# An eight-core gated cross-attention stack: half loads, zero products in TensorE's first steps, new orders

**Profiler page.** One profiled execution on the slowest core, in us unless ns is written; L12 is line 12 of the kernel. 1 busy time (PEld: TensorE's weight loads), 2 busy tenths in 40 slices (PEclk: granted clock), 3 DMA queues, 4 the chain that ended last, 5 costly groups with the idle time before them and its releaser, 6 DMA issues.

```text
span 132.0 us, 3914 instructions; the slowest of 8 cores (130.3 to 132.0 us)
## 1 busy us (share of the span) xinstructions
PE 118.8 (90%) x1485; PEld 90.1 (68%) x1485; DVE 95.2 (72%) x217; ACT 87.1 (66%) x185; POOL 90.9 (69%) x139
## 2 busy tenths in 40 slices
PE   6729998999989999699987999999999999999960
PEld 2204566978767789588976888887866866768740
DVE  0066899986599475489876989889966977596830
ACT  3136877797536887656267777568598988398820
POOL 8736578169998799986482754944167389699592
PEclk9965799999999999999999999999999999999998
DMA  3988999218200185200510063000000000001111
GB/s 75 192 249 264 282 335 329 104 41 234 90 5 0 8 224 156 91 5 0 174 69 0 0 190 150 20 7 0 0 0 5 2 2 5 0 9 31 35 35 40
DMA packets 6398, 11.41 MB, mean 86 GB/s; under 512 B 992, under 2 KB 2424, under 8 KB 6380
## 3 DMA queue, kind: packets, MB, share of 16 engines
q1 hardware_dynamic: 6380, 11.16, 28.8%
HBM read 10.70 MB, written 0.46 MB: 85 GB/s over the span
## 4 chain that ended last, share of the span: by engine, by line
PE 59%; POOL 13%; DVE 10%; issue 7%; ACT 7%; POOLq 1%; ACTq 0%; DVEq 0%
PE path_ps L382 21%; PE quad L382 20%; PE quad L444 6%; PE quad L636 4%; DVE mx L1217 4%; POOL ln_rs L1493 2%; PE quad L617 2%; POOL p_lo L1504 2%; PE path_ps L465 2%; POOL ln_sh L1496 1%; PE quad L512 1%; PE quad L641 1%; DVE ln_st L1189 1%; ACT p_hi L903 1%; POOL xres L1575 1%
## 5 line engine op out<-in xcount | busy, mean ns | idle before, releaser
L1575 POOL TENSOR_TENSOR xres<-xres,lin 112x256 f32<-112x256 f32 x32 | 27.0, 845 | 8.3 <-ACT lin L971 6.8
L971 ACT ACTIVATE lin<-quad,cgS 112x256 f32<-112x256 f32 x32 | 13.4, 473 | 5.8 <-PE quad L382 5.7
L1504 POOL TENSOR_TENSOR p_lo<-pT,p_hi 125x896 f16<-125x896 f32 (+1 forms) x8 | 11.6, 1461 | 4.2 <-ACT p_hi L903 4.2
L875 ACT ACTIVATE xn<-xres,ln_sh,ln_rs 112x255 f32<-112x255 f32 (+1 forms) x16 | 9.6, 598 | 5.9 <-POOL ln_sh L1496 5.8
L382 PE MATMUL quad<-wexs_hi,xT_hi 128*112 128x512 f16 x32 | 12.4, 387 | 0.0
L382 PE MATMUL quad<-wexs_hi,xT_lo 128*112 128x512 f16 x32 | 12.1, 379 | 0.0
L382 PE MATMUL quad<-wexs_lo,xT_hi 128*112 128x512 f16 x32 | 12.1, 379 | 0.0
L1490 POOL TENSOR_SCALAR ln_ve<-ln_mv 112x1 f32<-112x1 f32 x16 | 4.7, 291 | 9.5 <-DVE ln_mv L1192 8.7
L1299 DVE TENSOR_REDUCE mx<-quad 112x8 f32<-112x896 f32 x8 | 8.6, 1088 | 3.3 <-PE quad L617 3.2
L1493 POOL TENSOR_TENSOR ln_rs<-ln_ve,cst 112x1 f32<-112x1 f32 x16 | 9.3, 579 | 2.4
L1307 DVE TENSOR_TENSOR p_lo<-pT,p_hi 112x896 f16<-112x896 f32 x8 | 9.9, 1246 | 1.3 <-ACT p_hi L960 1.3
(11 more groups left out here) (210 smaller groups left out, 445.6 us busy)
## 6 DMA issues: line engine op xcount, KB each, us to landing
wex<-in_w_exp SPq DMA_DIRECT2D x4, 512.0 KB, 5.5
keys<-in_ctx_n SPq DMA_DIRECT2D x4, 375.0 KB
lin<-in_w_lin SPq DMA_DIRECT2D x5, 256.0 KB, 5.9
last_ex<-in_last_rows SPq DMA_DIRECT2D x4, 256.0 KB, 7.1
ctf<-in_ctx_T SPq DMA_DIRECT2D x2, 375.0 KB, 6.8
wex<-in_ctx_T SPq DMA_DIRECT2D x2, 375.0 KB, 7.4
last<-in_last_rows SPq DMA_DIRECT2D x1, 516.0 KB, 7.9
wqk<-in_w_qk SPq DMA_DIRECT2D x1, 512.0 KB, 8.5
```

The lines of the kernel that those rows point to most:

```text
L875: act.activation(xn[b][:, 0:w], xres[:, b, 0:w], ACT.Identity, bias=ln_sh[b][:], scale=ln_rs[b][:])\
L971: act.activation(part[:, e, :], shared("EFHI"[j], b)[0:LQ, 0, n * D:(n + 1) * D], ACT.Identity, scale=cgS[b][:, e:e + 1]).then_inc(weighed ...
L1504: pool.tensor_tensor(p0(p_lo, b)[:, :, cs, :, 0:LQ].rearrange("p r c j q -> p r (c j) q"), p0T(b)[:, :, cs].rearrange("p r c (j q) -> p r ...
L1575: pool.tensor_tensor(xres[:, b], xres[:, b], part[:, e, :], ALU.add).then_inc(added.sem(b), 1)
```

**Starting point.**

- time, median of 3 runs: 134.1 us (133.14 to 134.75)
- profiled execution: 133.78 us; span of its slowest core 132.0 us (all cores 130.3 to 132.0)
- TensorE (PE) busy: 118.8 us, 90%
- VectorE (DVE) busy: 95.2 us, 72%
- GpSimd (POOL) busy: 90.9 us, 69%
- ScalarE (ACT) busy: 87.1 us, 66%
- chain that ended last, by engine: PE 59%, POOL 13%, DVE 10%, issue 7%, ACT 7%

**Task.**

```python
x = x + tanh(g_xattn[0]) * attn0(ln(x), ctx)     # 4 heads of 64; q = x Wq.T, k = ctx Wk.T, v = ctx Wv.T; Wo, bo
x = x + tanh(g_ffn[0])   * ffn0(ln(x))           # x (W + up_aux lora_up lora_down down_aux).T + b
x = x + tanh(g_xattn[1]) * attn1(ln(x), ctx)     # one head of 256, no scale
x = x + tanh(g_ffn[1])   * ffn1(ln(x))           # self-attention, 16 heads of 16, plus the two best of 8 experts:
# gate = softmax(x Wg + bg); moe = sum over the top 2 of gate_e * (x We + be)
```

**Modification.**

- The transposed context and `Wk` are loaded by halves of channels, each with a semaphore of its own; `Wk` is also split into hi and lo by halves.
- Sixteen products of zeros, two to a call, stand among PE's first steps.
- In the key projection the last of five terms (low part of `Wk`, upper channels) used all 128 rows, which hold the channels twice; now each half of the outputs takes 64 rows, one the lower 64 and the other the upper 64. So a projection still has 10 matmuls, two of them on 64 rows.
- The last sum of sequence 3 (its attention onto the residual) goes from GpSimd to VectorE.
- The context rows (`ctx_n`) are padded from 125 to 128 partitions, and some weights' rows in memory to multiples of 256 bytes.
- Loads, bank turns and the lists of calls of all engines are reordered.

```diff
-                sp.dma_start(ctf[b], ctx_T[b]).then_inc(ct_in.sem(b), DMA)
+                sp.dma_start(ctf[b][:, n], ctx_T[b][:, n, 0:LK]).then_inc(ct_in[n].sem(b), DMA)
...
-                sp.dma_start(ctn[b], ctx_n[b]).then_inc(cn_in.sem(b), DMA)
+                sp.dma_start(ctn_all[b], ctx_n[b]).then_inc(cn_in.sem(b), DMA)
...
-            load_x(1)
-            load_x(0)
-            load_wk()
-            load_ctx_T(0)
-            load_ident()
-            load_gates()
-            load_ctx_T(1)
-            load_wq()
+            load_ident()
+            load_wk(0)
+            load_wq()
+            load_x(0)
+            load_ctx_T(1, 0)
+            load_ctx_T(0, 0)
+            load_wk(1)
+            load_ctx_T(0, 1)
+            load_ctx_T(1, 1)
+            load_x(1)
...
+            load_ctx_T(1, 2)
+            load_ctx_T(1, 3)
             load_wf()
-            load_ctx_T(3)
             load_ffn1()
+            load_experts(0)
+            load_ctx_T(0, 3)
             load_layer1()
...
+            def keep_clock(n):
+
+                for _ in range(2):
+                    mm(bank(2), zeros[:, 0:P], zeros[:], start=True, stop=True)
...
+            def low_term(half, cs, ks, w, b):
+
+                r = slice(half * HD0, (half + 1) * HD0)
+                return lin_lo[r, w, 1, cs], (kvA[b][r, 2, ks], kvs[r, b, ks])[half]
...
                     for m in range(KD):
-                        end = mm(o[:, m, 0:LK], *terms[m][n], start=(n == 0), stop=(n == 4))
+                        w, x = terms[m][n] if n < 4 else low_term(m, slice(m * P, (m + 1) * P), slice(0, LK), WK, b)
+                        end = mm(o[:, m, 0:LK], w, x, start=(n == 0), stop=(n == 4))
...
             warm_up()
+            keep_clock(5)
+            keep_clock(6)
+            keep_clock(3)
+            rows_T(0, 0)
             project_k(0)
-            rows_T(0, 0)
             project_k(1)
+            keep_clock(0)
+            keep_clock(4)
             project_q(0)
             lora_1()
             rows_T(0, 1)
             scores0(0, 0)
-            lora_2()
             project_v(0)
             scores0(1, 0)
+            lora_2()
+            keep_clock(1)
             project_q(1)
-            rows_T(0, 2)
             max0_T(0)
-            scores0(1, 1)
-            lora_3()
+            keep_clock(2)
             scores0(0, 1)
             scores0_T(0, 0)
+            lora_3()
+            scores0_T(1, 0)
+            scores0(1, 1)
+            keep_clock(7)
             project_v(1)
...
+            def add_last_attention(b):
+                dve.wait_ge(*pv2.after("norm", b))
+                dve.wait_ge(*added.after("e7", b))
+                tt(xres[:, b], xres[:, b], oatt[b][:], ALU.add).then_inc(added.sem(b), 1)
...
             add_experts(3, 3)
-            add_attention(3)
```

More of the change, by code:

```diff
@@ L68, in flamingo_kernel @@
     NB, LQ, D = x.shape
-    _, LKP, NKC, DN = ctx_n.shape
-    LK = LKP * NKC
+    _, _, NKC, DN = ctx_n.shape
+    LK = k_rows.shape[1]
+    LKP = LK // NKC
     KD = D // P
@@ L75, in flamingo_kernel @@
     NG = E // 2
-    DA = w_l1kT.shape[2]
+    DA = D + BIAS_LO + 1
     BATCHES = range(NB)
@@ L137, in flamingo_kernel @@
         NR = D + NQK + NVG
+        NRP = NR + -NR % 64
         last = sb("last", [P, NR])
@@ L154, in flamingo_kernel @@
         k_lo = [t[:, KD * LK:2 * KD * LK].rearrange("p (k l) -> p k l", k=KD) for t in keys]
-        ctn = [t[0:LKP].bitcast(F32).rearrange("p (c d) -> p c d", c=NKC) for t in keys]
+        ctn_all = [t[:].bitcast(F32).rearrange("p (c d) -> p c d", c=NKC) for t in keys]
+        ctn = [t[0:LKP] for t in ctn_all]
         V0 = NKC * H0 * (HD0 + 1)
@@ L209, in flamingo_kernel @@
         part = lin[0:LQ].rearrange("p w k n -> p (w k n)")[:, 0:E * D].rearrange("p (e n) -> p e n", e=E)
-        gates_in, ident_in, consts_in, wk_in, wv_in, wq_in, wo_in, blin_in, wf_in, lora_in, layer1_in, ffn1_in = (sem(n + "_in") for n in (
-            "gates", "ident", "consts", "wk", "wv", "wq", "wo", "blin", "wf", "lora", "layer1", "ffn1"))
+        gates_in, ident_in, consts_in, wv_in, wq_in, wo_in, blin_in, wf_in, lora_in, layer1_in, ffn1_in = (sem(n + "_in") for n in (
+            "gates", "ident", "consts", "wv", "wq", "wo", "blin", "wf", "lora", "layer1", "ffn1"))
         wex_in = [sem(f"wex{j}_in") for j in range(NG)]
@@ L220, in flamingo_kernel @@
         A_s = chain("A_s", "ps hi lo")
-        wk_s, wv_s, wq_s, wo_s = (chain(n + "_s", "hi lo") for n in ("wk", "wv0", "wq", "wo"))
+        wk_in = [sem(f"wk{n}_in") for n in range(2)]
+        wk_s = [chain(f"wk{n}_s", "hi lo") for n in range(2)]
+        wv_s, wq_s, wo_s = (chain(n + "_s", "hi lo") for n in ("wv0", "wq", "wo"))
         wf_s, wqk_s, wvg_s = (chain(n + "_s", "less_last hi lo") for n in ("wf", "wqk", "wvg"))
         wex_s = [chain(f"wex{j}_s", "less_last hi lo") for j in range(NG)]
-        x_in, ct_in, cn_in = chains("x_in", "x", DMA), chains("ct_in", "c", DMA), chains("cn_in", "c", DMA)
+        x_in, ct_in, cn_in = chains("x_in", "x", DMA), [chains(f"ct{n}_in", "c", DMA) for n in range(2)], chains("cn_in", "c", DMA)
         stored = sem("stored")
@@ L319, in load_layer1 @@
             def load_layer1():
-                for t, w in ((l1q, w_l1qT), (l1k, w_l1kT), (l1r, last_l1q), (wv1, w_l1v)):
+                for t, w in ((l1q, w_l1qT), (l1k, w_l1kT[:, 0:KD * (DA)].rearrange("p (k n) -> p k n", k=KD)), (l1r, last_l1q), (wv1, w_l1v[:, 0:KD * (D + 1)].rearrange("p (k n) -> p k n", k=KD))):
                     sp.dma_start(t[:], w).then_inc(layer1_in, DMA)
             def load_ffn1():
-                for t, w in ((wqk, w_qk), (wvg, w_vg)):
+                for t, w in ((wqk, w_qk), (wvg, w_vg[:, 0:KD * (NVG)].rearrange("p (k n) -> p k n", k=KD))):
                     sp.dma_start(t[:], w).then_inc(ffn1_in, DMA)
@@ L694, in _ @@
             values0(0)
+            project_k(3)
             scores0(1, 2)
-            project_k(3)
+            project_q(3)
             out0_T(0)
-            project_v(2)
[L699 to L703, removed]
+            values0(1)
+            scores0(0, 3)
+            scores0(1, 3)
+            project_o(0)
+            max0_T(2)
+            out0_T(1)
+            project_v(2)
+            scores0_T(1, 2)
+            project_o(1)
             scores0_T(0, 2)
-            scores0(0, 3)
-            project_o(1)
-            scores0_T(1, 2)
             rows_T(1, 0)
@@ L710, in _ @@
             layer1_A()
+            scores0_T(1, 3)
+            rows_T(1, 1)
             ffn0(0)
-            rows_T(1, 1)
             scores0_T(0, 3)
@@ L722, in _ @@
             query_keys(0)
-            query_keys(1)
             values0(3)
             scores1(0)
-            scores1(1)
-            out0_T(3)
+            query_keys(1)
             max1_T(0)
             rows_T(1, 2)
-            max1_T(1)
+            out0_T(3)
             scores1_T(0)
             project_o(3)
+            ffn0(2)
             sums1(0)
-            ffn0(2)
+            scores1(1)
             out1(0)
+            max1_T(1)
+            rows_T(1, 3)
             scores1_T(1)
-            rows_T(1, 3)
+            rows_T(2, 2)
+            ffn0(3)
             sums1(1)
-            ffn0(3)
-            rows_T(2, 2)
+            query_keys(2)
             rows_T(3, 0)
             out1(1)
-            query_keys(2)
+            scores1(2)
             project_vg(0)
+            rows_T(2, 3)
             project_qk(0)
[L746 to L749, removed]
             max1_T(2)
             query_keys(3)
+            experts(0, 0)
+            scores1_T(2)
             rows_T(3, 1)
-            scores1_T(2)
-            experts(1, 0)
+            scores2(0, 0)
+            scores2(1, 0)
+            scores1(3)
             sums1(2)
-            scores2(0, 0)
-            project_vg(1)
-            scores1(3)
+            max1_T(3)
             project_qk(1)
             out1(2)
-            max1_T(3)
-            max2_T(0)
-            experts(2, 0)
             scores1_T(3)
             scores2(0, 1)
-            scores2_T(1, 0)
+            project_vg(1)
             sums1(3)
@@ L769, in _ @@
             rows_T(3, 2)
+            experts(1, 0)
+            max2_T(1)
+            project_vg(2)
             out1(3)
-            max2_T(1)
+            max2_T(0)
             project_qk(2)
             scores2_T(1, 1)
+            experts(2, 0)
+            scores2_T(1, 0)
+            experts(0, 1)
+            experts(1, 1)
+            scores2(1, 2)
+            rows_T(3, 3)
             experts(3, 0)
-            project_vg(2)
-            scores2(1, 2)
-            experts(0, 1)
             scores2_T(0, 0)
-            rows_T(3, 3)
-            experts(1, 1)
+            experts(2, 1)
             scores2(0, 2)
-            experts(2, 1)
-            scores2_T(0, 1)
+            experts(0, 2)
             project_vg(3)
-            project_qk(3)
-            experts(0, 2)
```

(339 more changed lines are left out.)

75 lines of the change are left out of this document (33 added, 42 removed), and 8 rows, old and new, of the table TURNS.

**After the run.** The changed kernel is slower: 138.81 us as the median of 10 runs (lowest 136.44), against 133.77 us for the kernel before in the same jobs (132.96 to 134.81). The profiled execution took 138.25 us.

The account below looks back on a forecast made before the run. PE, busy for 118.8 of 132.0 us, was taken to set the end; clock at the start -2.5, paired low terms -0.7, zero products +1.1 and tail -0.4 gave -2.5 us, so 131.6 us, range 129.2 to 134.0 us.

Parts of the forecast that it names:

- the other reorderings I count as nothing: Closing term of the sum: reordered loads, bank turns and call lists not priced elsewhere, put at 0 us.
- the strongest way to a slower time: Load queue: sequence 3's last context half lands late behind the first experts, VectorE stalls, 136 us; no chance of its own.
- all slower ways together: Whole kernel: every outcome slower by over 1%, chance 0.11.
- the zero products bridge PE's wait: PE's start: zeros fill the idle 6.6 to 9.9 us, first two key projections run at full clock, 2.5 us back.
- the 1.4 us forecast: PE's start and work: 2.5 us given back by the clock, against 1.1 us of zero products on the path.
- It shouldn't start much sooner: First key projection: loads ahead stay about as large, some 940 instead of 855 KB, so its start hardly moves.
- its sum: Whole kernel: clock -2.5, paired low terms -0.7, zero products +1.1, tail -0.4, together -2.5 us.
- Paired low terms: Key projections: halves side by side save one of ten matmuls, 0.17 us in each of four, 0.7 us in all.
- The tail: Behind PE's end: one sum goes from 0.73 us on GpSimd to about 0.34 us on VectorE, 0.4 us less.
- The two rows behind the forecast: Tail: profile rows read as the moved sum's times, 0.73 us on GpSimd and about 0.34 us on VectorE.

**Why the prediction was wrong.**

The forecast was 131.6 us (129.2 to 134.0), faster by over 1% with a chance of 0.70; the kernel came out slower by 2.65% (1.85 to 3.44%).

**The main cause of the slower time is one place in the load queue.** The lower half of sequence 3's context, needed at about 30 us, is issued behind the first experts, whose load waits until sequence 2's context has been split, at 23 to 25 us. So the load queue stands for some 11 us with nothing issued (from 14.2 to 24.85 us on the slowest core), and then the half comes behind 768 KB of experts. It was split on GpSimd from 30.1 us on the best cores and from 33.6 us on the worst; their spans were 130.6 and 136.5 us, and on the six cores between them a later split went with a longer span each time. With that half alone put ahead of the experts the kernel took 134.82 us, ratio 1.0022 instead of 1.0265. With the context of sequence 3 put behind the experts in the old kernel, it went from 134.5 to 143.35 us in one run.

The step of the prediction that failed is "the other reorderings I count as nothing". This term was put at 0 us; the place of this one load measured 1.0265 - 1.0022 = 2.4%, some 3.3 us. The prediction saw this very load and named it as the strongest way to a slower time, at 136 us, but gave all slower ways together a chance of 0.11. The trace of the kernel before could have priced it. On its slowest core sequence 2's context was split by 25.8 us, the first experts then take some 1.3 us to issue, and a context load took 6.2 to 8.5 us to land: by this estimate a load behind them lands at 33 us or later. The same trace has sequence 3's context split on GpSimd from 28.5 to 30.2 us on the eight cores and its projection at 33.2 us on the slowest. On these numbers a load some 3 us late on a nearly gapless PE was the likely case, not a rare one. That the time is set by the slowest of eight cores makes it worse: on two cores the half came in time, which did not help the time.

**The clock at the start.** The forecast was that the zero products bridge PE's wait, keep the clock up, and give back 2.5 us, with 1.1 us of cost on the path. The mechanism holds, but not on every core: with the half in time and x loaded first, the two projections took 3.25 us on a core that kept its clock, instead of the 5.87 us of the slowest core before; on the slowest core of the changed kernel, whose clock fell, they took 4.74 us. With the half in time the products were worth about 1 us net (ratio 1.0094 without them, 1.0022 with them; the intervals overlap), against the 1.4 us forecast.

**The start time.** "It shouldn't start much sooner" was too kind: the first projection starts 1.9 us later (median of the cores 10.2 instead of 8.3 us), which takes back most of the gain from the clock. The step counted the bytes of the loads ahead and left out what the new lists put between: the row scale of sequence 0. It now stands ahead of the context's split on GpSimd, and the transposes of the scaled rows stand ahead of the first projection in PE's own list; PE waited 1.70 to 2.73 us for these rows on the eight cores. The scale needs x, which is fourth in the queue instead of second and landed at 7.21 us on the slowest core. No run puts either list back, so what each adds stays open. With x loaded first, the identity with a constant that the scale needs second, and Wq behind the second half of Wk, the kernel with the half in time fell from a ratio of 1.0022 to 0.9864 (132.68 us); that this is near the forecast 131.6 us is no proof of its sum, as it took other places for three loads. In part the fall is the start: cores whose clock stayed up had a median span of 130.3 instead of 130.9 us. In part it is the clock, which fell on some core in 2 of 6 executions instead of 7 of 8, where such a core's span was some 2 us longer. Why it fell less often is not shown.

**The small terms.** Paired low terms: 0.17 us per projection was forecast, 1.70 - 1.54 = 0.16 us was measured. The tail was forecast 0.4 us shorter; between the end of PE's last matmul and the end of the span there were 132.0 - 127.46 = 4.5 us before and 136.5 - 133.0 = 3.5 us after, so 1.0 us shorter. The sum itself took 0.42 us on VectorE, against 0.72 us on GpSimd, so 0.3 us of it; the rest is the change of lists at the end, not taken apart. The two rows behind the forecast were misread: the one of 0.73 us on GpSimd is the last sum of the experts, not the attention's, and the one of 0.34 us on VectorE is the part of an instruction that lay on the chain, where whole instructions of that line took 0.41 to 0.43 us.

**What to carry to other kernels.**

In a queue that issues in order, a load that waits for a buffer holds back every load behind it, for as long as it waits and then for its own transfer; put loads that wait for nothing ahead of it, and price a reordered load by its issue time in the trace plus its time to landing against the first use. When products are added to bridge an engine's wait, look at when the work behind the wait can start in the new lists, as the wait itself may have grown. On a chip whose slowest core counts, read the spread of the cores first: 130.6 to 136.5 us told here that something arrived at different times, which the mean of one core can't tell.

**What the runs showed of the hardware.**

The same VectorE instruction (128 x 375, two inputs in SBUF) took 0.55 us where it began before GpSimd's long subtraction `p_lo` (125 x 896), and 1.85 to 1.98 us on the six cores where `p_lo` had begun first; so the late half cost 1.3 us more than its lateness there. The eight cores, which run the same program, began to split the same half at 30.1 to 33.6 us. With the zero products in place the clock still fell on two cores of the kernel with the half in time: on core 3 PE's wait behind the products was 2.93 us and the clock 0.65 in 9.9 to 13.2 us; on core 0 it was 1.91 us and the clock stayed at 1.00. The length of the wait alone doesn't tell them apart: on core 5 it was 2.69 us and the clock 0.67, on core 4 2.75 us and the clock 1.00; and in the changed kernel the one core whose clock fell, to 0.59, had waited 1.95 us, while one that waited 2.73 us kept 1.00.
